# Graph, LSTM and attention on one core: the value copy moves to VectorE, half of the first norm to GpSimd, the masks are split

**Trace summary.** How to read it: one execution, slowest core, us unless ns; L and a number is a source line. 1 busy time by engine, 2 the same in 40 slices (tenths; PEclk the granted TensorE clock), 3 DMA queues, 4 the chain that set the end, 5 groups by cost and what they waited for, 6 DMA issues and landing times.

```text
span 479.1 us, 9899 instructions
## 1 busy us (share of the span) xinstructions
PE 453.6 (95%) x3477; PEld 366.2 (76%) x3477; DVE 363.1 (76%) x780; ACT 369.3 (77%) x991; POOL 221.6 (46%) x245
## 2 busy tenths in 40 slices
PE   8999999999999999999999999987999999999972
PEld 7899898867777899999888877865666676667651
DVE  1787788887777777777665568676899999999765
ACT  3688888887676666676765656579999999999995
POOL 1033333446354533333432223211488888887655
PEclk9999999999999999999999999999999999999996
DMA  6332120100000000000000001000011131111003
GB/s 175 112 89 62 45 62 25 44 1 0 1 2 0 1 1 1 0 0 2 0 1 0 0 24 44 1 23 23 25 46 45 47 84 53 46 46 45 25 25 88
DMA packets 30508, 15.73 MB, mean 33 GB/s; under 512 B 1120, under 2 KB 30464, under 8 KB 30464
## 3 DMA queue, kind: packets, MB, share of 16 engines
q1 hardware_dynamic: 30112, 15.01, 11.1%
q10 hardware_dynamic: 352, 0.15, 0.1%
HBM read 10.96 MB, written 4.19 MB: 32 GB/s over the span
## 4 chain that ended last, share of the span: by engine, by line
PE 71%; ACT 18%; DVE 6%; issue 4%; POOL 1%; ACTq 0%; POOLq 0%; DVEq 0%
PE bank L616 17%; PE bank L617 16%; PE bank L618 16%; ACT probs L1105 13%; PE bank L832 3%; PE bank L650 3%; PE bank L627 3%; DVE neg_max L1321 3%; PE bank L637 3%; PE bank L846 2%; PE bank L784 2%; PE bank L762 1%; PE bank L821 1%; ACT gate L1049 1%; ACT gate L1004 1%
## 5 line engine op out<-in xcount | busy, mean ns | idle before, releaser
L1049 ACT ACTIVATE gate<-bank,gate_bias 128x512 f32<-128x512 f32 (+1 forms) x182 | 112.7, 665 | 22.3 <-PE bank L618 21.2
L1105 ACT ACTIVATE probs<-bank,neg_max 128x128 f32<-128x128 f32 x240 | 86.0, 416 | 6.8 <-DVE neg_max L1321 6.8
L508 POOL TENSOR_TENSOR cell<-gate,cell 128x512 f32<-128x512 f32 (+1 forms) x32 | 43.0, 1345 | 80.4 <-ACT gate L1049 80.2
L616 PE MATMUL bank<-state_hi,wih_lo 128*128 128x512 f32 (+1 forms) x182 | 71.6, 393 | 1.5 <-ACT gate L1004 0.9
L618 PE MATMUL bank<-state_hi,wih_hi 128*128 128x512 f32 (+1 forms) x182 | 70.9, 390 | 0.0
L617 PE MATMUL bank<-state_lo,wih_hi 128*128 128x512 f32 (+1 forms) x182 | 70.9, 390 | 0.0
L1055 ACT ACTIVATE cell_tanh<-cell 128x512 f32<-128x512 f32 (+1 forms) x50 | 30.7, 614 | 50.3 <-DVE cell L1302 45.7
L1105 ACT ACTIVATION_READ_ACCUMULATOR probs<-bank,neg_max 128x1 f32 x240 | 61.3, 255 | 0.0
L616 PE MATMUL bank<-hid_hi,whh_lo 128*128 128x512 f32 (+1 forms) x128 | 49.8, 389 | 0.0
L617 PE MATMUL bank<-hid_lo,whh_hi 128*128 128x512 f32 (+1 forms) x128 | 49.0, 383 | 0.0
L618 PE MATMUL bank<-hid_hi,whh_hi 128*128 128x512 f32 (+1 forms) x128 | 48.9, 382 | 0.0
(11 more groups left out here) (147 smaller groups left out, 1067.0 us busy)
## 6 DMA issues: line engine op xcount, KB each, us to landing
xr<-in_x SPq DMA_DIRECT2D x32, 256.0 KB, 2.9
out_dram<-res SPq DMA_DIRECT2D x15, 256.0 KB, 2.4
w_raw<-in_L_gnn_Wih SPq DMA_DIRECT2D x4, 256.0 KB, 3.5
w_raw<-in_L_gnn_Whh SPq DMA_DIRECT2D x3, 256.0 KB, 3.2
out_dram<-res_last SPq DMA_DIRECT2D x2, 128.0 KB, 2.3
wqkv<-in_L_gnn_W SPq DMA_DIRECT2D x1, 192.0 KB, 2.6
wg<-in_L_gnn_Wg ACTq DMA_DIRECT2D x2, 64.0 KB, 2.3
bg_rows<-in_L_gnn_bg SPq DMA_DIRECT2D x2, 64.0 KB, 4.6
```

The costliest lines, as they stand in the source:

```text
L508: pool.tensor_tensor(c, columns(gate[j.turn][GATE_F], j.p), c, ALU.mult).then_inc(kept_done, 1)
L616: pe.matmul(out_bank, lo, x_hi, start=first, stop=False)
L1049: act.activation(columns(gate[j.turn][k], p), columns(bank[:, j.banks + k, :], p), GATE_FUNCTION[k], bias=gate_bias[:, 4 * (p - 1) + k:4 * ...
L1105: e = act.activation(probs[h][:, b, :], bank[:, S_BANK[h], batch(b)], ACT.Exp, bias=neg_max[:, h, b:b + 1], accum_out=den[q][:, b * HEADS ...
```

**Timings so far.**

- time, median of 3 (lowest to highest): 481.31 us (481.0 to 481.57)
- profiled execution: time, span: 480.98 us, 479.1 us
- PE busy: 453.6 us (95%)
- DVE busy: 363.1 us (76%)
- ACT busy: 369.3 us (77%)
- POOL busy: 221.6 us (46%)
- granted TensorE clock, mean: 0.992

**Computes.**

```python
# x: [64, 128, 128] (batch, step, feature), adj: [128, 128]
h = relu(adj @ (x @ Wg0 + bg0))
h = relu(adj @ (h @ Wg1 + bg1))
for p in 1, 2, 3, 4:            # an LSTM over windows of p steps; its last state replaces the window's last step
    last = lstm(Wih[p-1], Whh[p-1], bih[p-1], bhh[p-1], windows(h, p))
    h[:, p-1::p, :] = last
x1 = layernorm(x + h)
q, k, v = split(x1 @ W)         # 4 heads of 32
attn = softmax(q @ k.T / sqrt(32) + where(adj == 0, -inf, 0))
out = layernorm(x1 + attn @ v)
```

**Patch.** VectorE, not ScalarE, copies the values of groups 1 to 15 out of PSUM, between its third and fourth maximum. GpSimd norms batches 2 and 3 of x1 from group 3 on, and VectorE batches 0 and 1; whoever reads x1 waits for both. GpSimd's gather of states is gone, and every group is transposed in place. The masks of heads 0 to 2 wait for the exponentials of those heads alone; the last head's scores start their bank and its mask is added behind them. The maxima of heads 0 to 2 wait for the scores, that of head 3 for the last mask too. On TensorE the second transposition of probabilities stands ahead of the values, and the states ahead of the third.

```diff
 gpsimd
-            def gather_state(g, q):
-                ...
-                pool.tensor_copy(hg[q][:], state[:, :, bass.ds(g * GB, GB)].rearrange("k t b -> k b t")).then_inc(hg_done, 1)
+            def half_norm1(g, q):
+                if not exists(g):
+                    return
+                pool.wait_ge(rstd1_done, g + 1)
+                for b in range(GB // 2, GB):
+                    last = pool.tensor_scalar(x1_of(g)[:, b, :], y[q][:, b, :], mv1[q][:, b, 0:1], rstd1[q][:, b:b + 1],
+                                              ALU.subtract, ALU.mult)
+                last.then_inc(x1_half, 1)
 ...
                 add_x1(g - 2, q)
                 norm2(g - 3, r)
                 rstd_1(g + 3, r)
+                half_norm1(g + 3, r)
                 rstd_2(g - 2, q)
-                gather_state(g + 5, r)
 tensor
+                pe.wait_ge(hid_done, HALF_JOBS if g < GROUPS // 2 else ALL_JOBS)
 ...
-                    h = state[:, :, g * GB + b] if g < IN_PLACE else hg[q][:, b, :]
-                    mm = pe.transpose(bank[:, HGT_BANK.get(g, TOKEN_BANK), batch(b)], h, ident[:])
+                    mm = pe.transpose(bank[:, HGT_BANK.get(g, TOKEN_BANK), batch(b)], state[:, :, g * GB + b], ident[:])
 ...
 def masks(g):
-                    pe.wait_ge(exp_done, g * HEADS)
+                    pe.wait_ge(exp_done, g * HEADS - 1)
                 for c in range(HEADS):
-                    for h in range(HEADS):
+                    for h in range(HEADS - 1):
 ...
+            def last_mask():
+                h = HEADS - 1
+                for c in range(HEADS):
+                    rows = head((h + c) % HEADS)
+                    mm = pe.matmul(bank[head(c), S_BANK[h], :].rearrange("i (b j) -> i b j", b=GB), ident_bf[rows, rows],
+                                   mask[rows, h:h + 1, :].to_broadcast([HEAD_DIM, GB, P]), start=False, stop=True)
+                mm.then_inc(s_mm, 1)
 def scores(g, q):
+                reach(pe, exp_done, g * HEADS)
                 for b in range(GB):
                     for h in range(HEADS):
+                        unmasked = h == HEADS - 1
                         mm = pe.matmul(bank[:, S_BANK[h], batch(b)], queries[q][head(h), batch(b)], keys[q][head(h), batch(b)],
-                                       start=False, stop=b == GB - 1)
+                                       start=unmasked and b == 0, stop=not unmasked and b == GB - 1)
                 mm.then_inc(s_mm, 1)
+                last_mask()
 body
                 turn_probs(g, 0)
+                turn_probs(g, 1)
                 values(g - 1, r)
-                turn_probs(g, 1)
                 turn_x1(g + 2, q)
                 masks(g + 1)
                 scores(g + 1, r)
+                turn_states(g + 4, q)
                 turn_probs(g, 2)
-                turn_states(g + 4, q)
                 turn_probs(g, 3)
 scalar, body
                 exponentials(g, q, 1)
-                copy_v(g + 1, r)
                 exponentials(g, q, 2)
 vector
+            def copy_v(g):
+                if not exists(g):
+                    return
+                dve.wait_ge(v_mm, g + 1)
+                reach(dve, pv_mm, g - 2)
+                dve.tensor_copy(v[g % 3][:], bank[:, VALUE_BANK, :].rearrange("t (b d) -> t b d", b=GB)).then_inc(v_done, 1)
 maximum
-                dve.wait_ge(s_mm, g + 1)
+                dve.wait_ge(s_mm, g * 2 + (1 if h < HEADS - 1 else 2))
 norm1
-                for b in range(GB):
+                for b in range(GB if g < FIRST else GB // 2):
 body
                 copy_k(g + 1, r)
                 maximum(g, 2)
+                copy_v(g + 1)
                 maximum(g, 3)
                 copy_q(g + 1, r)
```

More of the change, by code:

```diff
@@ L40 @@
 FIRST = 3
-IN_PLACE = 5
 MASKED = -1e30
@@ L166, in build @@
         early_mem.close()
-        hg = [sb(ctx, f"hg{q}", [P, GB, STEPS]) for q in range(2)]
         y = [sb(ctx, f"y{q}", [P, GB, DIM]) for q in range(2)]
@@ L283, in build @@
             sem(s) for s in ("cell_done", "tanh_done", "hid_done", "hid_hi_done", "hid_split", "last_hi_done", "last_split"))
-        hg_done, hgT_mm, y_done, bn1_done, mv1_done, rstd1_done, x1_done = (
-            sem(s) for s in ("hg_done", "hgT_mm", "y_done", "bn1_done", "mv1_done", "rstd1_done", "x1_done"))
+        hgT_mm, y_done, bn1_done, mv1_done, rstd1_done, x1_done, x1_half = (
+            sem(s) for s in ("hgT_mm", "y_done", "bn1_done", "mv1_done", "rstd1_done", "x1_done", "x1_half"))
         x1T_mm, x1T_done, q_mm, q_done, k_mm, k_done, v_mm, v_done = (
@@ L514, in job @@
                     pool.tensor_tensor(lo, full, hi.bitcast(F32), ALU.subtract).then_inc(last_split, 1)
-            def gather_state(g, q):
-                if not exists(g) or g < IN_PLACE:
-                    return
-                reach(pool, hgT_mm, g - 1)
-                pool.tensor_copy(hg[q][:], state[:, :, bass.ds(g * GB, GB)].rearrange("k t b -> k b t")).then_inc(hg_done, 1)
             def rstd(g, q, mv, mv_done, var, var_done, rstd, rstd_done):
@@ L550, in add_x1 @@
                 pool.wait_ge(x1_done, g + 1)
+                reach(pool, x1_half, g - FIRST + 1)
                 pool.tensor_tensor(z_of(g)[:], z_of(g)[:], x1_of(g), ALU.add).then_inc(z_done, 1)
+            def half_norm1(g, q):
[6 more added lines that the diff above has]
+                last.then_inc(x1_half, 1)
             def norm2(g, q, batches=range(GB)):
@@ L573, in _ @@
             lstm_schedule(pool, job, between)
-            pool.wait_ge(hid_done, ALL_JOBS)
             def body(g, q):
@@ L768, in turn_x1 @@
                 pe.wait_ge(x1_done, g + 1)
+                reach(pe, x1_half, g - FIRST + 1)
                 if g not in X1T_BANK:
@@ L1064, in copy_x1T, with first_v @@
                 act.copy(x1T[q][:], bank[:, X1T_BANK.get(g, TOKEN_BANK), :]).then_inc(x1T_done, 1)
[L1066 to L1071, removed]
+            def first_v():
+                act.wait_ge(v_mm, 1)
+                act.copy(v[0][:], bank[:, VALUE_BANK, :].rearrange("t (b d) -> t b d", b=GB)).then_inc(v_done, 1)
             def copy_oT(g, q):
@@ L1154, in between @@
                     first_q()
-                    copy_v(0, 0)
+                    first_v()
                 if n == 4:
@@ L1346, in residual1 @@
                 reach(dve, x1_done, g - 1)
+                reach(dve, x1_half, g - 1 - FIRST)
                 dve.tensor_tensor(y[q][:], bank[:, HGT_BANK.get(g, TOKEN_BANK), :].rearrange("t (b d) -> t b d", b=GB),
@@ L1372, in copy_k @@
                 dve.wait_ge(k_mm, g + 1)
-                reach(dve, s_mm, g - 1)
+                reach(dve, s_mm, (g - 1) * 2)
                 dve.tensor_copy(keys[q][:], bank[:, K_BANK.get(g, TOKEN_BANK), :]).then_inc(k_done, 1)
@@ L1464, in last_half @@
                 dve.wait_ge(rden_done, g + 1 + i)
+                if i == 0:
+                    dve.wait_ge(x1_half, g - FIRST + 1)
                 heads = slice(half.start * HEADS, half.stop * HEADS)
```

**Effect.** Change in run time: -1.4%.

The changed kernel takes 474.69 us (474.35 to 474.94) against 481.31 us: a ratio of 0.9862, with a 95% interval of 0.9845 to 0.9879. It is 6.6 us faster; 4.8 us were forecast, and the time lies in the range given.

The account below looks back on a forecast made before the run. ScalarE and TensorE were taken to share attention's bound; 3 us from eleven groups plus 2 us from the last three made some 5 us of 481.3, giving 476.5 us, range 473.0 to 480.6.

Parts of the forecast that it names:

- The bound moves to TensorE: Attention groups: once ScalarE's loop shortens, TensorE takes most of it back, leaving 0.2 to 0.3 us saved in eleven groups.
- ScalarE's loop alone: Attention, masks through scores, maximum and exponentials: by this loop only, a group would be about 0.8 us shorter.
- It does the same matmuls: TensorE in attention: work unchanged, so only its 0.28 us of waiting and some small gaps can go.
- small gaps: TensorE in attention: idle time behind other engines that could go besides the 0.28 us wait; no size given.
- The strided loads: States transposed in place, eleven groups: weight loads 255 ns against 141, up to 0.46 us a group, half taken.
- even: VectorE in attention: gains a copy of about 0.63 us, gives away two norm pieces, 0.77 us together.
- The mask split: Attention: twelve of 16 mask matmuls leave the way from exponential to maximum, taking off about 0.33 us.
- The three last groups: End of attention, groups that turn no states: about 0.6 us saved in each, 2 us together.
- The way to be slower, 483.3 us: Strided loads cost all 0.46 us, 0.18 us a group net over eleven; value copy eats last groups' gain; slower 0.11.

**Why the prediction was right, and where its steps were off.**

**The main cause.** Before, a group of attention took 9.48 us, set by a loop from TensorE's masks and scores through VectorE's maxima and ScalarE's exponentials back to the masks. The change took ScalarE out of that loop, and half of the x1 norm out of the path that leads from VectorE to TensorE; the middle groups then run at TensorE's own 9.21 us, in which its chain has no gap, and the groups where TensorE has less to do at 8.7 us. The runs show both halves. With the masks and the value copy both put back, the kernel takes as long as before (482.3 us against 482.18, ratio 1.0002, 9.52 us a group). Of the two it is the copy that counts: with the masks alone put back nothing is lost (ratio 0.9835), with the copy alone put back 0.9% of the 1.4% is left (0.9912). With only the norm put back on VectorE, 0.4% is left (479.61 us against 481.49, ratio 0.9963).

**The bound moves to TensorE: right.** The prediction held that ScalarE's loop alone would allow about 0.8 us a group, and that TensorE would let 0.2 to 0.3 us through in eleven groups. The traces have 0.27 us there (9.48 to 9.21), and 0.77 us in the last two periods, in the second of which the chain runs through ScalarE again. TensorE is busy 69.88 of 70 us in the middle.

**"It does the same matmuls": the step that failed.** The prediction's sum for TensorE was its 0.28 us of waiting, less half of 0.46 us for strided weight loads, with the rest unchanged. That makes 0.05 us; the 0.2 to 0.3 us forecast needed "small gaps" to which it gave no number. The same matmuls did not take the same time, and that the total agreed is luck: two errors went opposite ways. Cutting four masks off the sixteen cost 0.23 us a group (0.35 and 0.32 against 0.44); with the masks back in one piece the middle groups ran at 9.0 us. So with the strided loads the stretch from a group's masks to the keys' projection grew from 3.44 us (402.35 to 405.79) to 3.77 (398.67 to 402.44). Against that, the stretch from the keys' projection to the next masks shrank by more than its wait: 6.04 us before (405.79 to 411.83) and 5.44 after (402.44 to 407.88), of which the wait was 0.28. Of the other 0.32 us, 0.15 lie at the keys' projection, which no longer comes right behind the sum that VectorE makes of the transposed states (it ended 0.15 us ahead of the projection before, 0.42 us after), 0.09 where the second transposition of probabilities was put next to the first, ahead of the values, and 0.08 at the transposition of x1. With the masks and the value copy put back but TensorE's new order kept, this stretch took 5.49 us without its wait of 0.55 (406.48 to 412.52); so neither the copy nor the split shortened it. That the new order did is likely, but the order alone was not tried. The Trainium skill says in "TensorEngine Tiling (Array Packing)", section Key Properties, that changing the tiling mode drains TensorE. The trace agrees as far as it goes: four full-height transpositions took 0.59 us right after 32-row matmuls and 0.44 us after other such transpositions.

**The strided loads: half of the worst case, as taken.** The states' four weight loads, read in place, are slower than from a gathered copy, and the prediction took 0.23 us a group of a possible 0.46 for it. With dense reads in their place (473.77 us, ratio 0.9822) the same four transpositions took 0.59 us and not 0.78, so the stride costs 0.19 us; the period fell by 0.11 only, as VectorE's norm then held TensorE back. The Trainium skill, in "SBUF — State Buffer", section Door 1: The DMA port swizzle, says that accesses which leave a 16-byte line pay for it. Reads 256 bytes apart agree: a weight load took 254 ns against 141.

**VectorE "even": right in the sum, too weak a statement.** The prediction set the copy that VectorE gains against the two norm pieces that it gives away. Its busy time in 70 us went from 64.27 to 65.28, which at the shorter period is 8.59 us a group against 8.70. But the exchange was necessary, which the prediction did not see. The value copy alone, moved in the kernel before, gave 478.55 us (against 481.49, ratio 0.9943) and 9.40 us a group, as VectorE's longer path to the x1 transposition then set the pace. With half of the norm on GpSimd, where the gather made room, the copy pays; whether GpSimd could have carried both was not tried.

**The mask split: no gain in the whole.** The prediction gave it 0.33 us a group on ScalarE's loop. It is worth 0.3 us in the last groups (8.7 against 9.0 us), and costs 0.21 in the middle ones; without it the ratio to the kernel before was 0.9835 (0.9818 to 0.9851), with it 0.9862 (0.9845 to 0.9879): no difference that these runs can tell. In the trace without it one early group lost about 1 us at a granted clock of 0.50, so the middle groups' gain may be hidden there.

**The size.** The forecast of 4.8 us less left out the two first periods, which saved 1.3 us: before the change TensorE waited for ScalarE's exponentials in both (2.18 and 0.41 us). The three last groups, counted at 0.6 us each, were two, at 0.77: states are turned three groups ahead of the scores, so only the last two periods turn none.

**The way to be slower, 483.3 us, did not come.** It needed strided loads at their full 0.46 us, and the value copy holding up the last maximum. The loads cost 0.19, and in the middle groups at most a group's first exponential still waited for a maximum, 0.15 us.

**What to carry to other kernels.**

When two engines are each within a few per cent of the period, relieving one shows only the distance to the other; ask which loop comes next, and price the changed work of that engine too. Moving a copy to a less busy engine can fail not for want of room but because the copy lengthens a path through that engine to another: here it paid only with something else taken off the same path. Matmuls that share the array side by side are not priced one by one: four of sixteen, cut off and run alone, took nearly as long as twelve.

**What the runs showed that was not expected.**

Near the start of attention TensorE's granted clock fell to half, 1.2 of 2.4 GHz, in the profiles of three kernels: those with the masks together again, with the values on ScalarE again, and with both. In the first of them TensorE had waited 1.46 us ahead of its masks at 325.34 us; the scores behind them took 1.82 us where they otherwise take 1.10, and this one group about 1 us longer than its neighbours. In the kernel before, TensorE waited 2.18 us at the same place and the clock stayed at full speed, and in the changed kernel, where TensorE waited 1.06 us behind the twelve early masks, it stayed up as well. So the length of that one wait does not tell whether the clock falls. Two pairs say it more sharply: with the value copy alone moved, TensorE waited 1.46 us there too and the clock stayed up, and with both parts put back it waited 2.20 us, about as long as in the kernel before, and the clock fell. How often it falls there in the timed executions is not known, and a part of the differences of about 1 us between these kernels may be due to it. In thirteen executions of the kernel before the time went with the mean granted clock, from 481.6 us at 0.995 to 482.6 us at 0.987.
